# Selective-scan stage rewritten: operands in PSUM, B and C rows by DMA, convolution in the input projection, work moved between engines

## The diff under test

In the scan stage: dx and the product B*x lie in PSUM, which takes all of it but two banks, shared by every projection and MLP piece. B and C rows are written once per sequence to DRAM and read back spread over 128 partitions by DMA, two steps ahead. The convolution is folded in four tap-weighted input projections that accumulate in PSUM. Residual sums are accumulated by a matmul with the identity; layer norms are applied by ScalarE, with VectorE keeping the statistics. The MLP gate's second operand is moved out of PSUM by ScalarE and multiplied by VectorE in one instruction per half. Softplus sums, dx and the output gate go from VectorE to GpSimd. States, the accumulator and B and C rows have two buffers each. The order of the pieces is new. The diff, cut:

```diff
...
-WM, WM_W = columns([("in", 2 * DI), ("xp", 2 * (DI + 96)), ("dt", 2 * DI), ("out", 2 * D), ("cw", 2 * TAPS),
+WM, WM_W = columns([("in", 2 * DI), ("tap", TAPS * DI), ("xp", 2 * (DI + 2 * NS)), ("dt", 2 * DI), ("out", 2 * D),
...
+            dA, h = [[pb(f"{n}{q}", [P, 2, GN]) for q in range(2)] for n in ("dA", "h")]
+            Bt, Ct = [[pb(f"{n}{q}", [P, GN]) for q in range(2)] for n in ("Bt", "Ct")]
+            ch = pb("ch", [P, 3, GN])
...
+            dx_ps = [PS[0][:, k * GN:(k + 1) * GN] for k in range(2)]
+            dbx_ps = PS[1][:, 0:GN]
+            bank = [PS[1][:, GN + c * BANK:GN + (c + 1) * BANK] for c in range(2)]
...
+            PE_STEPS = {0: ["out", "w3.1", "turn", "in0"], 1: ["in1"], 2: ["bc", "xp0"], 3: ["xp1", "dt0"],
+                        4: ["dt1", "turn0", "w1"], 5: ["w2", "z0"], 6: ["z1", "h1.0"], 7: ["h1.1", "h1.2"],
+                        8: ["h1.3", "h2.0"], 9: ["h2.1", "h2.2"], 10: ["h2.3", "w3.0"], 11: ["turn1", "w1", "w2"],
+                        12: ["h1.0", "h1.1"], 13: ["h1.2", "h1.3"], 14: ["h2.0", "h2.1"], 15: ["h2.2", "h2.3"]}
+            ACT_STEPS = {0: ["out", "w3.1", "turn", "in0"], 1: ["in1"], 2: ["root", "bc", "xp0"], 3: ["xp1", "dt0", "norm"],
+                         4: ["root1", "dt1", "turn0", "w1"], 5: ["w2", "z0"], 6: ["exp", "ln", "z1", "h1.0"],
+                         7: ["u", "h1.1", "h1.2"], 8: ["v", "h1.3", "h2.0"], 9: ["norm1", "h2.1", "h2.2"],
+                         10: ["h2.3", "w3.0", "init"], 11: ["turn1", "w1", "w2"], 12: ["root0", "h1.0", "h1.1"],
+                         13: ["h1.2", "h1.3"], 14: ["norm0", "h2.0", "h2.1"], 15: ["h2.2", "h2.3"]}
+            DVE_STEPS = {2: ["stats"], 3: ["stats1"], 4: ["nb"], 6: ["nb1"], 7: ["mul"], 12: ["stats0"], 13: ["mul"], 14: ["nb0"]}
+            POOL_STEPS = {8: ["soft0"], 10: ["soft1"], 11: ["soft2"], 12: ["dx"]}
+            SP_STEPS = {2: ["store0"], 3: ["residual"], 5: ["rows"], 11: ["store1"], 13: ["x"]}
...
+                    def load_rows(n, q):
+                        sp.dma_start(Bt[n % 2][:], rows_dram[q][n:n + 1, :].to_broadcast([P, GN])).then_inc(s_B[n % 2], 16)
+
+                    def load_c_rows(n, q):
+                        sp.dma_start(Ct[n % 2][:], rows_dram[q][NS + n:NS + n + 1, :].to_broadcast([P, GN])).then_inc(s_C[n % 2], 16)
+
+                    def store_rows(q):
+                        sp.wait_ge(p_rows, 1).then_inc(p_rows, -1)
+                        sp.dma_start(rows_dram[q], rows).then_inc(p_out, 16)
...
+                                sp.wait_ge(s_Bfree, 1).then_inc(s_Bfree, -1)
+                                load_rows((n + 2) % NS, q)
+                                sp.wait_ge(s_Cfree, 1).then_inc(s_Cfree, -1)
+                                load_c_rows((n + 2) % NS, q)
...
-                        own(nc.scalar.copy(Cs[n % 2][:], Cp))
...
+                    def keep_dx():
+                        s.wait_ge(p_dx, 1).then_inc(p_dx, -1)
+                        for k in range(2):
+                            s.wait_ge(s_dxfree, 1).then_inc(s_dxfree, -1)
+                            nc.scalar.copy(dx_ps[k], low[:, k, :]).then_inc(s_dx, 1)
...
+                            elif piece == "u":
+                                s.wait_ge(p_out, 16).then_inc(p_out, -16)
+                                s.sem_inc(p_stored, 1)
+                                own(nc.scalar.activation(spare, low[:], ACT.Identity, bias=1.0))
+                            elif piece == "v":
+                                nc.scalar.activation(spare, spare, ACT.Copy, bias=-1.0).then_inc(p_back, 1)
...
-                    def scan_products(n, p):
-                        v.wait_ge(s_B, 1).then_inc(s_B, -1)
-                        for k in range(2):
-                            nc.vector.tensor_tensor(dBx[n % 2][:, k, :], Bp, dx[p][:, k, :], ALU.mult).then_inc(v_own, 1)
-
-                    def add_product(n):
-
-                        v.wait_ge(s_ch, 1).then_inc(s_ch, -1)
-                        if n not in POOL_ADDS:
-                            add = nc.vector.tensor_tensor(acc[:, 0, :], acc[:, 0, :], ch[:, 0, :], ALU.add)
-                            if n == NS - 1:
-                                add.then_inc(v_added, 1)
-                                v.wait_ge(v_added, 1).then_inc(v_added, -1)
-                                v.sem_inc(s_chfree, 1)
-                            else:
-                                add.then_inc(s_chfree, 1)
-
-                    def scan_states(n):
-                        for k in range(2):
-                            v.wait_ge(s_dA, 1).then_inc(s_dA, -1)
-                            if k:
-                                v.wait_ge(s_ch, 1).then_inc(s_ch, -1)
-                            nc.vector.tensor_tensor_scan(h[:, k, :], dA[n % 2][:, k, :], dBx[n % 2][:, k, :], 0.0, ALU.mult, ALU.add).then_inc(s_h, 1)
...
-                                    own(nc.vector.tensor_scalar(uu[:, k, :], xi[:, k, 0:GN], taps[:, k, 0:1], None, ALU.mult))
-                                for j in taps_now:
-                                    own(nc.vector.scalar_tensor_tensor(out=uu[:, k, :], in0=xi[:, k, j:j + GN], scalar=taps[:, k, j:j + 1],
-                                                                       in1=uu[:, k, :], op0=ALU.mult, op1=ALU.add))
...
-                                own(nc.vector.tensor_tensor(left, left, bc[q][:], ALU.subtract))
-                                own(nc.vector.tensor_copy(bc[q][32:64, :], left[32:64, :]))
-                                own(nc.vector.tensor_copy(bc[q][64:96, :], left[64:96, :]))
...
-                            elif piece == "soft0":
-                                v.wait_ge(p_ln, 1).then_inc(p_ln, -1)
-                                own(nc.vector.tensor_tensor(delta[q][:], delta[q][:], dx[q][:], ALU.add))
-                            elif piece == "soft1":
-                                own(nc.vector.tensor_scalar(dx[q][:], low, 1.0, 1.0, ALU.add, ALU.subtract))
-                            elif piece == "soft2":
-                                own(nc.vector.tensor_tensor(dx[q][:], low, dx[q][:], ALU.subtract))
-                            elif piece == "soft3":
-                                own(nc.vector.tensor_tensor(delta[q][:], delta[q][:], dx[q][:], ALU.add))
-                                v.sem_inc(p_delta, 1)
-                            elif piece == "dx":
-                                own(nc.vector.tensor_tensor(dx[q][:], delta[q][:], uu[:], ALU.mult))
...
+                    def product(n, k):
+                        nc.vector.tensor_tensor(dbx_ps, Bt[n % 2][:], dx_ps[k], ALU.mult).then_inc(s_dbx, 1)
+
+                    def states(n, k):
+                        take(s_dA)
+                        take(s_dbx)
+                        nc.vector.tensor_tensor_scan(h[n % 2][:, k, :], dA[n % 2][:, k, :], dbx_ps, 0.0,
+                                                     ALU.mult, ALU.add).then_inc(v_state, 1)
+
+                    def pass_on():
+                        take(v_state)
+                        v.sem_inc(s_h, 1)
+                        v.sem_inc(s_dAfree, 1)
...
+                            take(s_B[n % 2], 16)
+                            if n == 0:
+                                take(s_dx)
+                            product(n, 0)
+                            if n % 2:
+                                take(s_ch)
+                            states(n, 0)
...
+                            product(n, 1)
+                            take(s_ch)
+                            if n % 2:
+                                take(s_ch)
+                                nc.vector.tensor_tensor(acc[p][:, 0, :], acc[p][:, 0, :], ch[:, 0, :], ALU.add)
+                            steps(n, p, mlp, late)
+                            states(n, 1)
...
+                            if piece == "soft0":
+                                take(p_ln)
+                                own(nc.gpsimd.tensor_tensor(delta[q][:], delta[q][:], soft[:], ALU.add))
+                            elif piece == "soft1":
+                                take(p_back)
+                                own(nc.gpsimd.tensor_tensor(spare, low[:], spare, ALU.subtract))
+                            elif piece == "soft2":
+                                own(nc.gpsimd.tensor_tensor(delta[q][:], delta[q][:], spare, ALU.add))
+                                g.sem_inc(p_xfree, 1)
+                                g.sem_inc(p_delta, 1)
+                            elif piece == "dx":
+                                nc.gpsimd.tensor_tensor(low[:], delta[q][:], uu[:], ALU.mult).then_inc(p_dx, 1)
...
+                            take(s_C[n % 2], 16)
+                            take(s_h)
+                            nc.gpsimd.tensor_tensor(ch[:, n % 2, :], h[n % 2][:, 0, :], Ct[n % 2][:], ALU.mult).then_inc(s_ch, 1)
+                            take(s_h)
```

(169 more changed lines are left out.)

465 lines of the change are left out of this document (192 added, 273 removed).

## The program it belongs to

```python
xi, z = jnp.split(x @ in_proj_w.T, 2, axis=-1)
xi = silu(causal_conv4(xi, conv_w) + conv_b)
delta, Bp, Cp = jnp.split(xi @ x_proj_w.T, [256, 272], axis=-1)
delta = softplus(delta @ dt_proj_w.T + dt_proj_b)
h = exp(delta[..., None] * A) * h + delta[..., None] * Bp * xi[..., None]   # scan over positions
y = sum_n(Cp * h) + xi * D_param
x = layernorm(x + (y * silu(z)) @ out_proj_w.T)
h = (silu(x @ w1.T * s1) * (x @ w2.T * s2))
h = gelu(gelu(h @ h1.T * t1) @ h2.T * t2)
out = layernorm(x + h @ w3.T * s3)
```

## Where the time went without the edit

| what | value |
|---|---|
| measured time, median of 3 runs (lowest, highest) | 3365.02 us (3361.93, 3365.36) |
| span of the profiled execution | 3366.4 us |
| busy: VectorE (DVE) | 2449.8 us, 73% |
| busy: GpSimd (POOL) | 1928.4 us, 57% |
| busy: TensorE (PE) | 1672.5 us, 50% |
| busy: ScalarE (ACT) | 1065.2 us, 32% |
| first and last scan step start | 1284.4 us, 3231.5 us |

### Its profile

The page is one execution under the profiler, slowest core; times in us unless marked ns, Lnnn a source line. Parts: engine busy times, 40 slices in busy tenths (PEclk is TensorE's granted clock), DMA queues, the critical chain, the costliest instruction groups (busy, mean ns, idle before and its releaser), DMA issues. The chain is left out here.

```text
span 3366.4 us, 23947 instructions
## 1 busy us (share of the span) xinstructions
PE 1672.5 (50%) x5960; PEld 948.8 (28%) x5960; DVE 2449.8 (73%) x2543; ACT 1065.2 (32%) x1173; POOL 1928.4 (57%) x902
## 2 busy tenths in 40 slices
PE   7643443200990042314655655655656655655477
PEld 6543443100770010102222223223223222222233
DVE  4658888500113438998998998988998998998961
ACT  1111211000440023423543543533543543543422
POOL 1127556176007715786676676676676677677740
PEclk8866655555995565656877877877877877877789
DMA  1400000011442210000000000000000000000000
GB/s 49 185 0 1 0 0 0 4 49 37 155 140 62 71 40 13 0 0 0 0 10 7 4 10 7 4 10 7 3 10 6 3 10 7 4 4 7 4 7 7
DMA packets 41193, 78.60 MB, mean 23 GB/s; under 512 B 6273, under 2 KB 22841, under 8 KB 40960
## 3 DMA queue, kind: packets, MB, share of 16 engines
q1 hardware_dynamic: 32896, 61.59, 5.3%
q0 software_dynamic: 8192, 15.89, 1.7%
HBM read 40.61 MB, written 37.75 MB: 23 GB/s over the span
## 5 line engine op out<-in xcount | busy, mean ns | idle before, releaser
L1303 POOL TENSOR_TENSOR m_ch<-m_h,m_Cs 128x1024 f32<-128x1024 f32 x128 | 504.9, 3944 | 572.1 <-POOLq L1302 287.6
L1143 DVE TENSOR_TENSOR_SCAN m_h<-m_dA,m_dBx 128x1024 f32<-128x1024 f32 x256 | 727.5, 2882 | 25.2 <-DVEq L1140 25.2
L1331 PE MATMUL ps<-m_bc,m_sel 96*128 96x512 bf16 x512 | 189.0, 508 | 667.6 <-PEq L1444 610.4
L1306 POOL TENSOR_TENSOR m_ch<-m_h,m_Cs 128x1024 f32<-128x1024 f32 x128 | 385.1, 3009 | 0.0
L1003 ACT COPY m_Cs<-ps 128x1024 f32<-128x1024 f32 x128 | 129.3, 1010 | 609.6 <-ACTq L1002 609.6
L1124 DVE TENSOR_TENSOR m_dBx<-ps,m_dx 128x1024 f32<-128x1024 f32 x256 | 299.4, 1211 | 22.3 <-DVEq L1122 22.3
L1010 ACT ACTIVATE m_dA<-m_delta,m_rate 128x1024 f32<-128x1024 f32 x256 | 275.6, 1138 | 40.6 <-ACTq L1008 39.7
L1331 PEld LDWEIGHTS ps<-m_bc,m_sel 96*128 96x128 bf16 x512 | 50.6, 112 | 809.5 <-issue 794.9
L1314 POOL TENSOR_TENSOR m_acc<-m_acc,m_ch 128x1024 f32<-128x1024 f32 x88 | 252.1, 2865 | 38.8 <-POOLq L1281 27.1
L1420 PE MATMUL ps<-m_ha,wf 128*128 128x512 f32 x512 | 249.5, 642 | 4.7 <-PEq L1337 2.9
L1420 PE MATMUL ps<-m_hb,wf 128*128 128x512 f32 x512 | 247.5, 638 | 2.1 <-PEq L1337 2.1
(11 more groups left out here) (204 smaller groups left out, 3632.7 us busy)
## 6 DMA issues: line engine op xcount, KB each, us to landing
slot_rows<-zeros SPq DMA_DIRECT2D x20, 512.0 KB, 15.4
e_xe<-slot_rows SPq DMA_DIRECT2D x16, 640.0 KB, 3.9
slot_outs<-e_ye SPq DMA_DIRECT2D x32, 320.0 KB, 2.2
a_x<-x_dram SPq DMA_DIRECT2D x8, 512.0 KB, 3.9
e_we<-moe_dram SPq DMA_DIRECT2D x16, 256.0 KB, 2.8
x_mid<-X SPq DMA_DIRECT2D x8, 512.0 KB, 2.7
m_x_st<-x_mid SPq DMA_DIRECT2D x8, 512.0 KB, 3.6
m_xf<-x_mid SPq DMA_DIRECT2D x8, 512.0 KB, 3.6
```

The lines of the kernel that those rows point to most:

```text
L1143: nc.vector.tensor_tensor_scan(h[:, k, :], dA[n % 2][:, k, :], dBx[n % 2][:, k, :], 0.0, ALU.mult, ALU.add).then_inc(s_h, 1)
L1303: nc.gpsimd.tensor_tensor(ch[:, 0, :], h[:, 0, :], Cs[n % 2][:], ALU.mult).then_inc(s_ch, 1)
L1306: own(nc.gpsimd.tensor_tensor(ch[:, 1, :], h[:, 1, :], Cs[n % 2][:], ALU.mult))
L1331: mm = nc.tensor.matmul(dst[:, c * BANK:(c + 1) * BANK], sel[0:96, r:r + 1].to_broadcast([96, P]), bc[q][:, c * BANK:(c + 1) * BANK], star ...
```

## Expected

The prediction took GpSimd, at about 176 us, to bound each scan-stage body; with 17 us of stalls a body takes 193 us instead of 246.5, eight save 428, and 3365 - 428 gives about 2940 us, range 2810 to 3070.

## Timing with the edit

Run time went down by 8.3%.

The changed kernel takes 3085.25 us, median of four runs (3082.06 to 3086.99), against 3364.36 us before: a ratio of 0.9168, 95% interval 0.9155 to 0.9181. It is faster by 8.3%, 279 us. The predicted 2940 us, with a range up to 3070 us, was too low by 145 us.

The account below looks back on a forecast made before the run.

Parts of the forecast that it names:

- This step of the prediction: Scan stage: scans reading one operand from PSUM were expected to be freed from GpSimd, as the product reading PSUM is.
- the bound of a body: Scan-stage body: GpSimd, given more work, was to become the bound at about 176 us, against about 160 us for VectorE.
- 17 us of stalls: Per body: charge for TensorE and ScalarE sharing two PSUM banks in strict order, giving a body of 193 us.
- the estimate of GpSimd: Per body: C products and short adds 93, long operations 59, handoffs 14, remaining collisions 10, about 176 us.
- the 24 us that the prediction allowed for handoffs and collisions: Within GpSimd's 176 us a body: 14 us for handoffs and 10 us for remaining collisions.
- The sum: Whole kernel: a 193 us body saves 53.5 us, eight save 428, so 3365 - 428 gives about 2940 us.
- what the prediction allowed for start and end: Prologue and tail, TensorE and ScalarE chains in both, were to stay within 20 us.
- the 428 us forecast: Scan stage: the saving of eight bodies at 53.5 us each.
- The way to the other side: Scan stage: PSUM operands don't free scans; 73 us of scans exclude GpSimd's 176; 256 us a body, 3440 us; slower: 0.05.

## Afterwards

### Why the prediction was right in its direction and wrong in its size

**Why the kernel got faster: shown.** The main cause is that the product B*x lies in PSUM, so that a scan reads only one operand from SBUF and no longer collides with GpSimd. With the product put back into SBUF, all else kept but for one wait that has to come an instruction sooner, the kernel took 3264.9 us, 180 us more than the 3085.3 us of the change, which is 64% of the 279 us gained. The mean scan went from 2.28 to 3.44 us and GpSimd's mean long sum from 4.52 to 5.92 us, while VectorE's idle time before the products, where that wait stands, grew by only 22 us in all. This step of the prediction, that such scans are free of GpSimd as the product already was, held for all 256 scans (2.25 to 2.29 us). The Trainium skill, page "SBUF — State Buffer", section "Who interferes with whom", says that a VectorE instruction with two SBUF inputs contends with a GpSimd instruction that reads SBUF, and one with at most one such input (outside the faster two-port modes) doesn't; the traces agree, 3.44 against 2.28 us, and the sum beside a GpSimd operation, both inputs in SBUF, that took 5.57 us where the median of such sums was 2.28 us.

**The rest of the gain.** The other 99 us are what remains of the change with the product in SBUF. The split holds for this order of undoing only, as each part changes what the other is worth. The work taken off VectorE (convolution, bf16 splitting, softplus, dx, norms, gate) and the second buffers are the likely sources, less what they cost elsewhere. None of this was undone, alone or together, so where the 99 us come from is argued and not shown.

**Wrong step: the bound of a body.** The prediction held that GpSimd becomes the bound at 176 us a body and charged 17 us of stalls for TensorE and ScalarE sharing two banks, 193 us in all. The first body, which has no MLP beside it, took 174.7 us with GpSimd busy for 152 of them, so that the estimate of GpSimd was near there: the 24 us that the prediction allowed for handoffs and collisions stand against 23 us of idle time. In the seven bodies with an MLP GpSimd was not the bound: they took 211.2 us in the mean, and GpSimd stood idle for 61 of them (busy for 150, VectorE for 140). What set their length is the wait that goes round TensorE, ScalarE and VectorE, told in the next part. The term of the sum that was mis-sized is the stalls: 35 us above the 176, not 17. The stall comes mostly with the MLP and not with the preparation of the next sequence: GpSimd was idle for 23 us in the first body (preparation alone), for 56 of 191.5 us in the last (MLP alone, GpSimd busy for 135) and for 62 of 215 us in a body with both. Taking VectorE's accumulator sums and GpSimd's preparation out, 30 us of busy time a body, shortened the first body by 23.1 us and each other body by only 5.1 us (3017.8 us in all).

**What the stall is.** By the trace, a dependency goes round three engines that each keep a fixed order: VectorE waits for decays that ScalarE issues behind all its evictions, ScalarE waits for TensorE's blocks, TensorE for a free bank, for the last eviction as data, or for a multiplication that stands in VectorE's order behind the waiting scan. No single edit removed it. Per body, four banks in place of two gave 7.7 us (3029.2 us), three of four convolution taps left out 6.2 us for 7.0 us less of TensorE's busy time (3024.6 us), the multiplication one step sooner 3.4 us (3060.5 us), and decays issued one state at a time lost 2.4 us, with 16 us more of table loads on ScalarE (3101.1 us). That each wait taken away is partly replaced by the next is seen in the timelines: with four banks TensorE's wait for the gate multiplication grew from 12.5 to 14.1 us, and with the multiplication one step sooner TensorE's wait fell to 3.7 us while VectorE waited 11.9 us before it. What the bodies would reach with several such edits together was not tried.

**The sum.** Seven bodies at 211.2 instead of 193 us are 127 us too little gained. The first body's saving was 5 us larger than an eighth of the forecast. The first scan starts 3.7 us later and the end after the last gate takes 16.3 us longer: 20 us, just within what the prediction allowed for start and end, but with nothing for it in its central sum. Together 142 us, which is the miss between the 428 us forecast and the 286 us of the profiled executions. Why the end grew wasn't isolated. With four banks it still took 136.7 us from the last gate's start, so two banks explain little of it. ScalarE was busy there for 43.9 us, against 24.0 us before:

```profile
3243.60:3366.40 122.80, 96.89 (x312) 49.38 (x312) 23.09 (x74) 23.96 (x32) 5.71 (x8) 0.95 0.02 7
...
2941.10:3080.20 139.10, 100.90 (x306) 50.66 (x306) 11.94 (x50) 43.87 (x70) 4.48 (x1) 0.88 0.02 6
```

The first row is the kernel before, the second the changed one (length, busy PE, PEld, DVE, ACT and POOL, granted clock, DMA share, GB/s).

**The way to the other side** assumed that scans and all of GpSimd's work exclude each other, at 256 us a body and 3440 us in all. With the product back in SBUF they did collide, and the kernel still took 3264.9 us, 175 us less than that price. A body with an MLP took 230 us, although the same work of the two engines keeps them busy for 140 and 150 us in the changed kernel, where they collide much less. So about 60 us of it or more still ran side by side.

### What to carry to other kernels

When VectorE and GpSimd run side by side for a whole stage, look for long instructions whose longest time is far above the median (here scans of 2.28 us that took up to 6.54). Then try one operand in PSUM before moving work about, and count what the PSUM is taken from: here two banks were left for TensorE's results, and with four a body took 7.7 us less. After work is moved off the bound engine, add up the new bound from busy times only where that engine is alone in the loop; where several engines in fixed order hand blocks round a small ring, read the waits between them as a term of its own, since here it was 35 us in 211. A wait that the trace shows is not a saving of its length: cutting one of 12.5 us down to 3.7 us gave 3.4 us a body.

### What the runs showed of the hardware that was not expected

Spreading B and C rows by DMA, 256 transfers that write 512 KB each and land in 3.5 and 3.6 us (medians of the B and of the C rows), raised the DMA share in the bodies from 2% to 25%; VectorE nevertheless waited only 79 us in all before 186 products in 1,300 us of the scan stage, 0.42 us each and 3.6 us at most.

A scan and a multiplication of the same number of elements are not equal on VectorE: with one operand in PSUM, 1024 elements took 2.28 us as a scan and 1.23 us as a product. On GpSimd 1024 elements of a two-input operation took 2.35 us and 2048 took 4.52 us.
